# ProductKeys: one-hot turns in two slots, a second tile computed like the first, two products of the last tile on VectorE

## The diff under test

- The 64 matmuls that turn the one-hots are issued as two groups of 32 (chunks 0 and 1, chunks 2 and 3), after the sums of head 3 and of head 5; ranks and sums of heads stand between them.
- Tile 1 takes its exponentials as tile 0 did: GpSimd subtracts the maxima (L1000) and ScalarE takes one exponential over 512 columns, in place of 16 with a bias each; VectorE subtracts the best score, and ScalarE takes one exponential over 64 columns in place of 8.
- For heads 2 and 5 of the last tile (products 58 and 61) VectorE makes the product itself, just before its weighting, and GpSimd leaves them out.

```diff
-    TURN = 4
+    TURNS = (3, 5)
+    OWN = (58, 61)
+    WHOLE = 2
...
-        self.turn_pe(pe, 0)
+        self.turn_pe(pe, 0, 0)
+        self.turn_pe(pe, 0, 1)
...
-                if h == self.TURN and t + 1 < NT:
-                    self.turn_pe(pe, t + 1)
+                if h in self.TURNS and t + 1 < NT:
+                    self.turn_pe(pe, t + 1, self.TURNS.index(h))
...
-    def turn_pe(self, pe, t):
+    def turn_pe(self, pe, t, half):
...
-        for c in range(4):
+        for c in range(2 * half, 2 * half + 2):
...
-        mm.then_inc(net["p_nqT"], 1)
+        if half:
+            mm.then_inc(net["p_nqT"], 1)
...
     def exp_act(self, act, ch, t):
-        if t == 0:
-            act.wait_ge(net["p_diffs"], 1)
-            act.activation(self.ed[:, 0, :], flat(self.dd), ACT.Exp).then_inc(net["p_ed"], 1)
+        if t < self.WHOLE:
+            act.wait_ge(net["p_diffs"], t + 1)
+            act.activation(self.ed[:, t, :], flat(self.dd), ACT.Exp).then_inc(net["p_ed"], 1)
             return
...
     def total_act(self, act, ch, t):
         act.wait_ge(net["p_best"], 2 * t + 1)
-        if t == 0:
+        if t:
+            act.wait_ge(net["p_inverse"], t)
+        if t < self.WHOLE:
             act.activation(flat(self.e8), flat(self.d8), ACT.Exp).then_inc(net["p_totals"], 1)
             return
...
-                dve.wait_ge(net["p_pairs"], i + 1)
+                if i in self.OWN:
+                    dve.wait_ge(net["p_factors"], t + 1)
+                    dve.wait_ge(net["p_summed"], i - self.RING + 1)
+                    ch.link(self.product(dve, t, h))
+                else:
+                    dve.wait_ge(net["p_pairs"], i + 1 - sum(k < i for k in self.OWN))
...
-            if t:
+            if t >= self.WHOLE:
                 ins.then_inc(net["p_best"], 1)
...
+        if t >= self.WHOLE:
+            return
         if t:
-            return
+            pool.wait_ge(net["p_ed"], t)
         pool.tensor_tensor(out=self.dd, in0=sim, in1=self.top[:, :, 0:1].broadcast_to([P, PC, PKEYS]),
                            op=ALU.subtract).then_inc(net["p_diffs"], 1)
+
+    def product(self, engine, t, h):
+
+        ed = self.ed[:, t % 2, :].rearrange("p (c v) -> p c v", c=PC)
+        fx = self.fx[:, t % 2, :].rearrange("p (h v) -> p h v", h=PH)
+        e = self.wgt[:, (t * PH + h) % self.RING, :].rearrange("p (x y) -> p x y", x=PKEYS)
+        return engine.tensor_tensor(out=e, in0=bc(fx[:, h, :], 2, PKEYS), in1=bc(ed[:, PH + h, :], 1, PKEYS),
+                                    op=ALU.mult)
...
+                if i in self.OWN:
+                    continue
...
-                pool.tensor_tensor(out=e, in0=bc(fx[:, h, :], 2, PKEYS), in1=bc(ed[:, PH + h, :], 1, PKEYS),
-                                   op=ALU.mult).then_inc(net["p_pairs"], 1)
+                self.product(pool, t, h).then_inc(net["p_pairs"], 1)
```

More of the change, by code:

```diff
@@ L603, in centre_dve @@
                           in1=bc(net.bank[4][:, 0:P], 1, self.EARLY), op=ALU.subtract).then_inc(net["p_centred"], 1)
-    def turn_pe(self, pe, t):
+    def turn_pe(self, pe, t, half):
         net = self.net
-        if t == 0:
-            pe.wait_ge(net["p_sim_copied"], self.LAST)
-            pe.wait_ge(net["p_rank_ident"], 1)
-        if t:
[L612 to L615, removed]
-        for c in range(4):
+        if half == 0:
+            if t == 0:
+                pe.wait_ge(net["p_sim_copied"], self.LAST)
+                pe.wait_ge(net["p_rank_ident"], 1)
+            if t:
+                pe.wait_ge(net["p_nqT_copied"], t)
+            if PH * (t - 1) + self.TURNS[0] > self.BACK:
+                pe.wait_ge(net["normed"], LN[1] + 1)
+            pe.wait_ge(net["p_routed"], t + 1)
+        for c in range(2 * half, 2 * half + 2):
             for j in range(PTOP):
@@ L844, in total_act @@
         act.wait_ge(net["p_best"], 2 * t + 1)
-        if t == 0:
+        if t:
+            act.wait_ge(net["p_inverse"], t)
+        if t < self.WHOLE:
             act.activation(flat(self.e8), flat(self.d8), ACT.Exp).then_inc(net["p_totals"], 1)
             return
-        act.wait_ge(net["p_inverse"], t)
         ch.link(act.activation(self.negbest, self.best[:, :, 0], ACT.Copy, scale=-1.0))
@@ L1024, in pool @@
                     pool.wait_ge(net["p_routed"], t + 2)
-                ed = self.ed[:, t % 2, :].rearrange("p (c v) -> p c v", c=PC)
-                fx = self.fx[:, t % 2, :].rearrange("p (h v) -> p h v", h=PH)
-                e = self.wgt[:, i % self.RING, :].rearrange("p (x y) -> p x y", x=PKEYS)
-                pool.tensor_tensor(out=e, in0=bc(fx[:, h, :], 2, PKEYS), in1=bc(ed[:, PH + h, :], 1, PKEYS),
-                                   op=ALU.mult).then_inc(net["p_pairs"], 1)
+                self.product(pool, t, h).then_inc(net["p_pairs"], 1)
                 if i == self.STATS + 2:
```

## The program it belongs to

```python
sim = jnp.einsum('pbnhd,hkpd->pbnhk', q, keys)
sx, ix = jax.lax.top_k(sim[0], TOPK)          # TOPK = 8 of 32 keys
sy, iy = jax.lax.top_k(sim[1], TOPK)
all_scores = (sx[..., :, None] + sy[..., None, :]).reshape(b, n, H, TOPK * TOPK)
all_indices = (ix[..., :, None] * NUM_KEYS + iy[..., None, :]).reshape(b, n, H, TOPK * TOPK)
scores, pk = jax.lax.top_k(all_scores, TOPK)
indices = jnp.take_along_axis(all_indices, pk, axis=-1)
wd = down_embed[indices]
wu = up_embed[indices]
h = gelu_new(jnp.einsum('bnd,bnhkd->bnhk', x, wd))
h = jax.nn.softmax(scores, axis=-1) * h
out = jnp.einsum('bnhk,bnhkd->bnd', h, wu)
```

## The kernel as it stood

| | before |
|---|---|
| time, median of 3 runs | 923.48 us (922.18 to 924.04) |
| profiled execution, its own time | 923.98 us |
| its span (slowest core) | 922.2 us |
| spans of the 8 cores | 914.8 to 922.2 us |
| TensorE (PE) busy | 803.2 us, 87% |
| VectorE (DVE) busy | 562.9 us, 61% |
| ScalarE (ACT) busy | 330.9 us, 36% |
| GpSimd (POOL) busy | 301.0 us, 33% |

### Its profile

How to read it: one execution, slowest core, us unless ns; L and a number is a source line. 1 busy time by engine, 2 the same in 40 slices (tenths; PEclk the granted TensorE clock), 3 DMA queues, 4 the chain that set the end, 5 groups by cost and what they waited for, 6 DMA issues and landing times.

```text
span 922.2 us, 11474 instructions; the slowest of 8 cores (914.8 to 922.2 us)
## 1 busy us (share of the span) xinstructions
PE 803.2 (87%) x3936; PEld 411.5 (45%) x3936; DVE 562.9 (61%) x1702; ACT 330.9 (36%) x694; POOL 301.0 (33%) x231
## 2 busy tenths in 40 slices
PE   6889767777979999989999998887899989999966
PEld 3456335655657434344433333343344334434433
DVE  1776579999896563852343355667888433532555
ACT  2344644333330011013343362353455754323222
POOL 0002447777667571761000500301000014434310
PEclk9999889999989999999999999989999999999877
DMA  8100500000000500003000042133012000000200
GB/s 256 51 1 25 176 1 1 1 1 2 1 1 1 196 1 0 1 1 116 3 0 1 4 74 34 22 73 62 1 58 100 2 1 0 0 1 0 92 0 6
DMA packets 16628, 31.55 MB, mean 34 GB/s; under 512 B 4926, under 2 KB 13486, under 8 KB 15150
## 3 DMA queue, kind: packets, MB, share of 16 engines
q1 hardware_dynamic: 15802, 30.72, 11.9%
q0 software_dynamic: 768, 0.10, 0.1%
HBM read 28.91 MB, written 1.70 MB: 33 GB/s over the span
## 4 chain that ended last, share of the span: by engine, by line
PE 60%; DVE 21%; issue 8%; POOL 4%; ACT 4%; DMA 2%; SPq 0%; POOLq 0%; DVEq 0%; ACTq 0%
PE banks L1482 6%; PE banks L1497 5%; DVE work L918 4%; PE banks L2281 4%; DVE late_weights L2122 3%; PE banks L1918 3%; PE banks L2282 3%; PE banks L2325 3%; PE banks L1896 3%; PE banks L634 3%; PE banks L620 3%; PE banks L1877 3%; DVE work L980 2%; PE banks L700 2%; PE banks L1129 2%
## 5 line engine op out<-in xcount | busy, mean ns | idle before, releaser
L1028 POOL TENSOR_TENSOR work<-work 128x1024 f32<-128x1024 f32 x64 | 123.0, 1956 | 57.2 <-DVE work L984 48.8
L2122 DVE TENSOR_REDUCE late_weights<-banks 128x1 f32<-128x512 f32 (+3 forms) x192 | 94.9, 550 | 17.7 <-PE banks L1879 14.4
L1944 ACT ACTIVATE work<-banks 128x1024 f32<-128x1024 f32 (+3 forms) x96 | 73.7, 809 | 60.3 <-PE banks L1898 45.4
L918 DVE SCALAR_TENSOR_TENSOR work<-banks,work 128x1024 f32<-128x1024 f32 x64 | 76.8, 1214 | 20.0 <-PE banks L700 12.1
L1548 ACT ACTIVATE work<-banks,expert_weights 128x512 f32<-128x512 f32 x68 | 46.3, 686 | 91.4 <-PE banks L1482 91.3
L238 POOL TENSOR_TENSOR rstd<-variance_eps,constants 128x4 f32<-128x4 f32 (+1 forms) x17 | 17.0, 998 | 181.5 <-DVE variance_eps L222 181.5
L634 PE MATMUL banks<-constants,work 128*128 128x128 f32 x512 | 72.4, 289 | 3.7 <-DVE expert_weights L932 3.6
L700 PE MATMUL banks<-work 128*128 128x512 bf16 x128 | 41.4, 409 | 39.1 <-DVE work L918 38.3
L1482 PE MATMUL banks<-xT,expert_weights 128*128 128x512 f32 x136 | 74.4, 632 | 0.7 <-ACT work L1548 0.7
L634 PEld LDWEIGHTS banks<-constants,work 128*128 128x128 f32 x512 | 64.3, 150 | 20.0 <-issue 11.1
L2246 POOL DMA_DIRECT2D work<-late_weights x24 | 12.7, 534 | 180.5 <-DVE late_weights L2119 140.0
(11 more groups left out here) (343 smaller groups left out, 1533.3 us busy)
## 6 DMA issues: line engine op xcount, KB each, us to landing
expert_weights<-in_e_w SPq DMA_DIRECT2D x2, 2176.0 KB
late_weights<-in_t_tw SPq DMA_DIRECT2D x1, 2048.0 KB, 8.8
work<-split_q SPq DMA_DIRECT2D x32, 64.0 KB
expert_weights<-in_t_tw SPq DMA_DIRECT2D x1, 2048.0 KB, 9.1
work<-split_k SPq DMA_DIRECT2D x8, 192.0 KB
expert_weights<-in_e_wg SPq DMA_DIRECT2D x1, 1152.0 KB, 7.7
expert_weights<-in_e_wu SPq DMA_DIRECT2D x1, 1152.0 KB, 11.2
expert_weights<-in_e_wd SPq DMA_DIRECT2D x1, 1152.0 KB, 11.8
```

The source lines that it names most:

```text
L918: dve.scalar_tensor_tensor(out=weights, in0=net.pairs[(2, 0)[h % 2]][:, :], scalar=8.0, in1=weights, op0=ALU.is_gt, op1=ALU.mult).then_inc ...
L1028: pool.tensor_tensor(out=e, in0=bc(fx[:, h, :], 2, PKEYS), in1=bc(ed[:, PH + h, :], 1, PKEYS), op=ALU.mult).then_inc(net["p_pairs"], 1)
L1944: act.activation(self.e[:, n % 2, 2 * pair:2 * pair + 2, lo:GW], net.pairs[2 + pair][:, :].rearrange("p (q t) -> p q t", q=2)[:, :, lo:GW] ...
L2122: dve.reduce_max(self.m[:, r, 2 * it + half, h:h + 1], bank[:, 0:width], AX.X).then_inc(net["f_unit_read"], 1)
```

## Forecast, written ahead of the run

VectorE was taken to be almost always at work in the eight routed tiles; middle +1.5, second tile -1.4 and last tile +2.9 gave +3.0 us, with 926.2 us predicted, range 921.5 to 929.5 us.

## Measured

Run time went up by 0.72%.

The changed kernel took 929.27 us in the median of three runs against 922.83 us in four runs of the kernel before: the ratio is 1.0072, with a 95% interval of 1.0051 to 1.0092. It is slower by 6.4 us. The profiled execution took 929.27 us, with spans of 920.3 to 927.5 us by core.

What follows compares the result with a forecast made beforehand.

Steps and rivals of the forecast that it cites:

- the time won at the rank is lost again behind ScalarE: Middle tiles: VectorE waits for ScalarE in place of TensorE, 0 to +0.3 us a tile.
- products on VectorE lengthen the last tile: Last tile: two products, estimated at 1.15 us each, go straight on VectorE's path, +2.3 us.
- the six loops between the second tile and the last: Middle tiles, including the one with eight output products: the split costs about +1.5 us in sum.
- the second tile -0.3 for -1.4: Second tile: sixteen exponentials and eight small ones become two instructions; the small ones' 1.64 us, less a little, comes off: -1.4 us.
- the last tile +2.0 for +2.9: Last tile: two products on VectorE add 2.3 us and the later turn 0.6 us, together +2.9 us.
- 1.08 us to spare: Middle tiles: ScalarE's last step ends 1.08 us before VectorE's reduction; the later turn eats about that slack.
- the 1.52 us wait for a rank: Middle tiles: VectorE's one wait per tile, for ranks behind TensorE's 4.03 us block of one-hot turns, should go.
- The loop with the output products: Tile carrying eight output products: ScalarE is already on the chain, so the later turn costs about 1.2 us.
- priced the clock only where it might help: Rival: clock holds up between halves, second half ends no later; about 1 us off in five tiles, about 920 us; faster: 0.23.
- GpSimd was not the limit: Last tile: VectorE ran its last seven weightings back to back, 8.44 us, ending after GpSimd's last product.
- The 0.6 us for the later turn: Last tile: the later second half of the turns adds 0.6 us.

## Afterwards

### Why the prediction was right in direction and too small

The forecast was 926.2 us, slower, in a range of 921.5 to 929.5; the kernel took 929.27 us against 922.83, so the time lies 0.2 us inside the upper end. (The forecast's own sum, +3.0 us on 923.48 us, gives 926.5.) The direction held, and so did two of the mechanisms: the time won at the rank is lost again behind ScalarE, and products on VectorE lengthen the last tile. The size did not. In the profiled executions, in the mean of the cores, the changed stage, from the routing of tile 0 to the last gate of this layer, grew by 4.45 us where +3.0 was forecast. With a loop taken from the routing of one tile to that of the next, that is: the six loops between the second tile and the last +2.8 for +1.5, the second tile -0.3 for -1.4, the last tile +2.0 for +2.9. That the last error runs against the other two, and so leaves the time just inside the range, is luck. The rest of the +6.4 us lies outside the stage and in the slowest core, below.

**The main cause: the split moved the end of the turns back, and ScalarE's chain for the next tile starts there.** It was foreseen that the freed rank would be worth little, because ScalarE copies the turned one-hots first and only then makes the 16 exponentials of the next tile, with 1.08 us to spare before VectorE needs them. With the turns in two slots alone the kernel took 926.19 us, 1.0038 times the time before. The loops at a granted clock of 1.00 show the chain by itself: there the turns ended 1.56 us later in the loop (10.73 for 9.17 us) and ScalarE's last step 1.56 us later (17.53 for 15.97). VectorE's reduction had 1.13 us to spare, so it came 0.46 us later, and the loop took 22.01 us in place of 21.55. With the 16 exponentials as one, the two-slot order took 21.55 us at that clock again and 923.03 us in all; the same cut in the one-block order left the stage at 190.80 us against 190.84. So what the split cost in these tiles at full clock was all on ScalarE's chain, which had slack only as long as the turns ended early.

**What was freed was read from one tile.** The forecast took the 1.52 us wait for a rank, and with it 23.2 us a tile, as true of every middle tile. The tile that it read had a granted clock of 0.93. In 15 of 24 such loops of the kernel before (three loops on 8 cores) the clock was 1.00, VectorE waited for nothing, and the loop took 21.55 us. There the split had nothing to free and cost 0.46 us. Where the clock was 0.92 to 0.93, it took away 1.5 us of waiting for ranks and brought in 1.0 us before the reduction and 0.25 us before the gate: 22.93 us for 23.17. Fewer loops ran at 1.00 after the change (6 of 24) than before (15), and this is part of the cost that was measured; but a kernel without the split, with tile 1 computed like tile 0, had only 8, so it is not shown that the split lowers the clock.

**The middle tiles were mis-sized.** They were to cost +1.5 us in six loops. Mean over the cores, they cost 2.8 us: the four middle loops +1.4, the one with the eight output products +0.3, the one with the layer norm +1.0. The +1.4 is no larger than the 1.7 us by which these four loops differ between kernels that have the same code there; the figures at equal clock above are firmer. The loop with the output products was put at +1.2 us because ScalarE was taken to be on the path there. At a clock of 1.00 it did take 1.2 us more (23.7 for 22.5 us in kernels without the split), but through another wait: the gate waits 1.75 us for TensorE's last sum, and with the 16 exponentials as one the loop still took 23.55 us. The mean shows only +0.3 because this loop had a clock of 0.93 on all 8 cores before (24.21 us) and of 1.00 on four cores after. So the size was right at equal clock and the path was wrong.

The loop with the layer norm was not thought to move: there the norm's transposes stand on TensorE behind the second half, and VectorE's statistics wait for them. The timeline after, slowest core; the kernel before has no such wait:

```profile
266.46 0.60 PE L167 MATMUL banks<-constants,yT 128*128 128x128 f32 x4
...
267.10 0.89 DVE L217 BATCH_NORM_STATS2 stats<-banks 128x6 f32<-128x128 f32 x4 [1.16 <-PE banks L167]
```

This loop took 26.1 us in every kernel with the split and 25.1 us in every kernel without, at any clock.

**The slowest core lost more than the mean.** In the slowest core after, three loops took 23.9, 23.9 and 25.6 us, where another core of the same execution had 22.0, 22.8 and 23.7. Its four middle loops came to 93.6 us, against 89.4 in the slowest core of before. The two cores differ in the clock that was granted. Two stretches, each one of these loops, first core 0, then core 6 (columns: us, busy time of PE, PEld, DVE, ACT and POOL, granted clock, DMA share, GB/s):

```profile
178.00:202.00 24.00, 17.44 (x144) 13.59 (x144) 21.77 (x88) 8.49 (x37) 16.41 (x9) 0.86 0.00 1
202.00:226.00 24.00, 17.42 (x144) 13.57 (x144) 21.76 (x88) 8.49 (x37) 16.41 (x9) 0.86 0.01 1
```

```profile
176.00:198.00 22.00, 15.71 (x144) 12.40 (x144) 21.50 (x88) 8.49 (x37) 16.41 (x9) 1.00 0.00 1
198.00:220.00 22.00, 16.48 (x144) 13.03 (x144) 20.83 (x87) 8.50 (x37) 16.41 (x9) 0.92 0.01 1
```

ScalarE is as busy in both and VectorE to within 1 us; TensorE has about 1 to 1.7 us more to do at the lower clock. With the split, TensorE's ranks and sums between the halves stand ahead of ScalarE's chain, and a loop at a clock of 0.86 took 23.9 us, where a loop at 0.85 took 22.9 before. The prediction priced the clock only where it might help. What makes one core's clock fall in a tile and not another's was not tested. Of the 5.8 us between the mean spans (917.3 to 923.1), 4.45 lie in this stage; 0.7 lie ahead of it and 0.7 behind, where the code is the same, and they are not explained.

**Tile 1 brought 0.3 us in place of 1.4.** The saving itself was foreseen rightly, but the price of VectorE's added subtraction over 64 columns was missing. It took 0.23 us in tile 0. In tile 1 it met a GpSimd product and took 1.23 us. The timeline after, slowest core:

```profile
117.49 5.76 POOL L1021 TENSOR_TENSOR work<-work 128x1024 f32<-128x1024 f32 x3
...
120.19 1.23 DVE L971 TENSOR_TENSOR work<-work 128x64 f32<-128x64 f32 x1
```

The three GpSimd products in 5.76 us end about 1.9 us apart, the second at 121.33 us; the subtraction ends at 121.42 us. The longer step holds back a weighting, behind that a rank and the similarities that ScalarE copies ahead of its small exponential. With tile 1 computed like tile 0 and nothing else changed, the loop took 27.90 us against 27.85 before; with that subtraction left out as well it took 26.50 us (one run), the 1.4 us of the forecast. The Trainium skill, page "SBUF — State Buffer", section "Who interferes with whom", says that a VectorE instruction with two inputs in SBUF contends with a GpSimd instruction that reads SBUF; its section "SBUF: two separate sides" calls the shared pair of ports an exclusive lock held for the whole instruction. By that rule the trace agrees: the subtraction is not slowed in proportion but ends 0.09 us after the product.

**The last tile cost 2.0 us, where 2.9 were forecast.** That GpSimd was not the limit there was right: VectorE ran its weightings without a pause of 0.1 us, and two products of 1.22 and 1.37 us (put at 1.15 each) went between them. With the products moved alone the last gate came 1.9 us later (13.00 against 11.09 us), less than their 2.59 us, in part because the last three weightings began 1.13 us apart in place of 1.30; that kernel took 925.61 us. The 0.6 us for the later turn showed in the gate before it with the split alone (15.03 against 14.39 us) and not after the whole change (14.48); this column moves by over 1 us between kernels without the split.

### What to carry to other kernels

When a block on one engine holds up another, list everything that waits for the block's end before cutting it: pieces with work between them end later, and whatever needs all of it (here a copy and 16 exponentials) starts later. Read the slack of each consumer in the trace, at the slower clock too; a wait that vanishes is worth only what the next consumer has to spare. Read it in more than one tile as well: here the wait that was to be freed stood only in the tiles with a lower clock. Work moved to an engine that runs without a pause costs most of its length (here 1.9 us of 2.59), and a small VectorE instruction put beside a long GpSimd one can cost the length of what is left of the long one.

### What the runs showed of the hardware that was not expected

- A VectorE subtraction of 128x64 f32 took 0.23 us with GpSimd idle and 1.22 to 1.23 us beside a GpSimd product, on all 8 cores of both traces that have it in tile 1.
- In the other direction, two GpSimd products beside a VectorE product took 4.69 us in place of 3.86, while the weightings of 1024 columns, which have one input in PSUM, ran beside GpSimd products at their usual 1.21 to 1.23 us.
- The 32 small matmuls of one half took 2.17 us where the granted clock was 0.50 of full speed, the lower of its two levels, and 2.13 us at 1.00: here the length of these small matmuls hardly depends on the clock. That of the ranks does: the two matmuls of a rank took 1.03 us at 0.50 and 0.60 us at 1.00. The granted clock around the first and the second half, core 0 after, with the columns as above:

```profile
206.00:208.00 2.00, 2.00 (x20) 1.67 (x20) 1.97 (x12) 0.00 (x0) 2.00 (x2) 0.50 0.00 0
208.00:211.00 3.00, 3.00 (x31) 2.41 (x30) 3.00 (x34) 0.00 (x0) 3.00 (x3) 0.59 0.02 5
211.00:215.00 4.00, 3.64 (x45) 3.13 (x43) 3.96 (x19) 0.31 (x1) 4.00 (x3) 1.00 0.01 2
```
